# Residual and row normalization of a hyperbolic graph layer: fused per tile, with the statistics instruction

### Which function is being tuned?

```python
def _layernorm(x, axis=-1, eps=1e-05):
    m = jnp.mean(x, axis=axis, keepdims=True)
    v = jnp.var(x, axis=axis, keepdims=True)
    return (x - m) / jnp.sqrt(v + eps)
...
    def _L1_gnn_ref(x, adj, weight, bias):
...
        support_t = adj @ x_tangent
        h = proj(expmap0(support_t, C_IN), C_IN)
        xt = jax.nn.relu(logmap0(h, C_IN))
        return proj(expmap0(xt, C_OUT), C_OUT)
    x = _layernorm(x + _L0_gnn_ref(x, adj, L0_gnn_W, L0_gnn_B), axis=-1)
    x = _layernorm(x + _L1_gnn_ref(x, adj, L1_gnn_weight, L1_gnn_bias), axis=-1)
    return x
```

### What does the change do?

It acts on the second half of a landing. The product of a row with its factor and the addition of the residual were two operations of VectorE on the whole 128 x 512 tile; they are now one scalar-tensor-tensor operation for each of its four 128 x 128 tiles. The mean and the variance were a sum, a scaling, a centring, a square on ScalarE and a second sum; they are now the statistics instruction and its aggregation, four of each. The row was then scaled in one operation; now four operations, one for each tile, subtract the mean and scale. The list of steps has two fewer on VectorE and one fewer on ScalarE, and the load of the next residual waits for the end of the sum instead of the end of the centring.

```diff
--- before.py
+++ after.py
@@ -107,8 +107,8 @@
 ROW_ENDS = [max(m for m, (q, _) in enumerate(LATE) if q == r) for r in range(NB)]
 
 
-LAND_VECTOR = (3, 9, 10, 12, 14, 15, 16, 17, 18, 20, 22, 23)
-LAND_SCALAR = (8, 11, 13, 19, 21)
+LAND_VECTOR = (3, 9, 10, 12, 14, 15, 16, 17, 20, 21)
+LAND_SCALAR = (8, 11, 13, 19)
 
 
 LAND_APART = 14
@@ -167,6 +167,8 @@
         center_sb = sb("center_sb", [P, P])
         c = sb("c", [P, 16])
         s = sb("s", [P, 32, T])
+        stats = sb("stats", [P, T, 6])
+        moments = sb("moments", [P, T, 2])
 
 
         with ExitStack() as first:
@@ -249,8 +251,7 @@
         relu_ready = sem("relu_ready")
         y_sq_ready = sem("y_sq_ready")
         relu_sq_ready = sem("relu_sq_ready")
-        y_dev_ready = sem("y_dev_ready")
-        dev_sq_ready = sem("dev_sq_ready")
+        y_sum_ready = sem("y_sum_ready")
         y_norms_ready = sem("y_norms_ready")
         y_roots_ready = sem("y_roots_ready")
         y_arg_ready = sem("y_arg_ready")
@@ -380,7 +381,7 @@
                     pool.wait_ge(y_o_ready, i + 1)
                     load_sums(i + 2)
                 if i + 1 < NB:
-                    pool.wait_ge(y_dev_ready, i + 1)
+                    pool.wait_ge(y_sum_ready, i + 1)
                     pool.dma_start(x_in[:, :, :], x1_blocks[i + 1]).then_inc(y_xin_loaded, 16)
                 pool.wait_ge(y_ready, i + 1)
                 pool.dma_start(out_blocks[i], row[:, :, :]).then_inc(out_stored, 16)
@@ -512,11 +513,8 @@
                     act.wait_ge(y_arg_ready, i + 1)
                     nc.scalar.activation(q(13), q(12), ACT.Exp, scale=-2.0).then_inc(y_tanh_ready, 1)
                 if stage == 3:
-                    act.wait_ge(y_dev_ready, i + 1)
-                    nc.scalar.activation(sq[:, :, :], row[:, :, :], ACT.Square).then_inc(dev_sq_ready, 1)
-                if stage == 4:
                     act.wait_ge(y_var_ready, i + 1)
-                    chained(nc.scalar.activation(q(1), q(0), ACT.Ln, scale=1.0 / P, bias=LN_EPS),
+                    chained(nc.scalar.activation(q(1), moments[:, :, 1].unsqueeze(1), ACT.Ln, bias=LN_EPS),
                             i * 2 + 4 + 2 * NB)
                     nc.scalar.activation(q(2), q(1), ACT.Exp, scale=-0.5).then_inc(y_rstd_ready, 1)
 
@@ -598,13 +596,6 @@
                 buf = wt[n % NX][:, :, :]
                 dve.wait_ge(e_ready, n + 1)
                 v.scalar_tensor_tensor(buf, pair[n % NA][:, :, :], 1.0, buf, ALU.is_lt, ALU.mult).then_inc(w_ready, 1)
-
-            def refined_rstd():
-
-                v.tensor_scalar(q(30), q(0), 1.0 / P, LN_EPS, ALU.mult, ALU.add)
-                link(v.scalar_tensor_tensor(q(31), q(2), -0.5, q(2), ALU.mult, ALU.mult))
-                link(v.tensor_tensor(q(30), q(30), q(31), ALU.mult))
-                link(v.scalar_tensor_tensor(q(3), q(30), 1.5, q(2), ALU.add, ALU.mult))
 
             def lift(i, k, early_sums=2):
 
@@ -822,26 +813,33 @@
                     mark(v.tensor_tensor(q(18), q(15), q(11), ALU.mult))
                 if stage == 6:
                     after_mark()
-                    link(v.tensor_tensor(x1_t[:, :, :], x1_t[:, :, :], wide(18), ALU.mult))
                     dve.wait_ge(y_xin_loaded, (i + 1) * 16)
                     if i > 0:
                         dve.wait_ge(out_stored, i * 16)
-                    mark(v.tensor_tensor(row[:, :, :], x1_t[:, :, :], x_in[:, :, :], ALU.add))
+                    for t in range(T):
+                        ins = v.scalar_tensor_tensor(row[:, t, :], x1_t[:, t, :], s[:, 18, t:t + 1], x_in[:, t, :],
+                                                     ALU.mult, ALU.add)
+                    ins.then_inc(y_sum_ready, 1)
                 if stage == 7:
-                    after_mark()
-                    link(v.tensor_reduce(q(3), row[:, :, :], AX, ALU.add))
-                    mark(v.tensor_scalar(q(1), q(3), -1.0 / P, None, ALU.mult))
+                    dve.wait_ge(y_sum_ready, i + 1)
+                    for t in range(T):
+                        ins = v.bn_stats(stats[:, t, :], row[:, t, :])
+                    link(ins)
+                    for t in range(T):
+                        ins = v.bn_aggr(moments[:, t, :], stats[:, t, :])
+                    ins.then_inc(y_var_ready, 1)
                 if stage == 8:
-                    after_mark()
-                    v.tensor_tensor(row[:, :, :], row[:, :, :], wide(1), ALU.add).then_inc(y_dev_ready, 1)
+                    dve.wait_ge(y_rstd_ready, i + 1)
+                    v.tensor_scalar(q(30), moments[:, :, 1].unsqueeze(1), LN_EPS, None, ALU.add)
+                    link(v.scalar_tensor_tensor(q(31), q(2), -0.5, q(2), ALU.mult, ALU.mult))
+                    link(v.tensor_tensor(q(30), q(30), q(31), ALU.mult))
+                    mark(v.scalar_tensor_tensor(q(3), q(30), 1.5, q(2), ALU.add, ALU.mult))
                 if stage == 9:
-                    dve.wait_ge(dev_sq_ready, i + 1)
-                    v.tensor_reduce(q(0), sq[:, :, :], AX, ALU.add).then_inc(y_var_ready, 1)
-                if stage == 10:
-                    dve.wait_ge(y_rstd_ready, i + 1)
-                    refined_rstd()
-                if stage == 11:
-                    v.tensor_tensor(row[:, :, :], row[:, :, :], wide(3), ALU.mult).then_inc(y_ready, 1)
+                    after_mark()
+                    for t in range(T):
+                        ins = v.tensor_scalar(row[:, t, :], row[:, t, :], moments[:, t, 0:1], s[:, 3, t:t + 1],
+                                              ALU.subtract, ALU.mult)
+                    ins.then_inc(y_ready, 1)
 
 
             state["base"], state["count"] = PRE_LINKS + NB * LIFT_LINKS, 0
```

More of the change, by code:

```diff
@@ L833, in land @@
-                    mark(v.tensor_scalar(q(1), q(3), -1.0 / P, None, ALU.mult))
-                if stage == 8:
-                    after_mark()
-                    v.tensor_tensor(row[:, :, :], row[:, :, :], wide(1), ALU.add).then_inc(y_dev_ready, 1)
-                if stage == 9:
-                    dve.wait_ge(dev_sq_ready, i + 1)
-                    v.tensor_reduce(q(0), sq[:, :, :], AX, ALU.add).then_inc(y_var_ready, 1)
-                if stage == 10:
-                    dve.wait_ge(y_rstd_ready, i + 1)
-                    refined_rstd()
@@ L843, in land @@
-                if stage == 11:
-                    v.tensor_tensor(row[:, :, :], row[:, :, :], wide(3), ALU.mult).then_inc(y_ready, 1)
+                    dve.wait_ge(y_sum_ready, i + 1)
[5 more added lines that the diff above has]
+                    ins.then_inc(y_var_ready, 1)
+                if stage == 8:
+                    dve.wait_ge(y_rstd_ready, i + 1)
[3 more added lines that the diff above has]
+                    mark(v.scalar_tensor_tensor(q(3), q(30), 1.5, q(2), ALU.add, ALU.mult))
@@ L847, in _ @@
+                if stage == 9:
+                    after_mark()
+                    for t in range(T):
+                        ins = v.tensor_scalar(row[:, t, :], row[:, t, :], moments[:, t, 0:1], s[:, 3, t:t + 1],
+                                              ALU.subtract, ALU.mult)
+                    ins.then_inc(y_ready, 1)
             state["base"], state["count"] = PRE_LINKS + NB * LIFT_LINKS, 0
```

### Where does the old version spend its time?

The page is one execution under the profiler, slowest core; times in us unless marked ns, Lnnn a source line. Parts: engine busy times, 40 slices in busy tenths (PEclk is TensorE's granted clock), DMA queues, the critical chain, the costliest instruction groups (busy, mean ns, idle before and its releaser), DMA issues.

```text
span 1935.0 us, 14332 instructions
## 1 busy us (share of the span) xinstructions
PE 1795.3 (93%) x4893; PEld 893.9 (46%) x4893; DVE 1678.4 (87%) x1886; ACT 1648.2 (85%) x1377; POOL 76.5 (4%) x126
## 2 busy tenths in 40 slices
PE   5877778798999999999999999999999999999995
PEld 3432323343444444444444444444444566666663
DVE  6999999999998999999989898999896487877787
ACT  7999999999999999999999999999993365545553
POOL 0000000000000000000000000000000000000001
PEclk9999999999999999999999999999999999999998
DMA  7555556585867676767667666676767999999992
GB/s 308 196 187 195 204 221 230 209 321 206 316 228 290 227 269 219 275 254 260 227 237 259 227 227 241 234 257 230 273 217 276 332 365 373 354 380 358 377 365 105
DMA packets 76217, 509.45 MB, mean 263 GB/s; under 512 B 9328, under 2 KB 10224, under 8 KB 18032
## 3 DMA queue, kind: packets, MB, share of 16 engines
q1 hardware_dynamic: 66384, 476.54, 66.7%
q0 software_dynamic: 9760, 31.99, 4.6%
HBM read 492.50 MB, written 15.99 MB: 263 GB/s over the span
## 4 chain that ended last, share of the span: by engine, by line
PE 50%; ACT 25%; DVE 19%; issue 4%; DMA 2%; SPq 0%; POOL 0%; ACTq 0%; DVEq 0%
PE acc L882 21%; PE acc L900 9%; ACT wt L417 8%; ACT wt L423 7%; ACT wt L411 7%; PE acc L965 7%; DVE wt L594 5%; PE acc L912 5%; DVE wt L600 4%; DVE pair_lo L774 3%; PE acc L955 3%; PE acc L957 2%; PE acc L956 2%; DMA pair<-in_adj 2%; ACT pair_hi L482 1%
## 5 line engine op out<-in xcount | busy, mean ns | idle before, releaser
L882 PE MATMUL acc<-wt,msg 128*128 128x512 f32 x2048 | 932.4, 604 | 98.9 <-DVE wt L600 98.8
L882 PEld LDWEIGHTS acc<-wt,msg 128*128 128x128 f32 x2048 | 389.2, 193 | 611.6 <-issue 479.5
L594 DVE SCALAR_TENSOR_TENSOR wt<-pair,wt 128x2048 f32<-128x2048 f32 x256 | 585.9, 2288 | 94.7 <-ACT wt L417 94.7
L600 DVE SCALAR_TENSOR_TENSOR wt<-pair,wt 128x2048 f32<-128x2048 f32 x256 | 584.5, 2284 | 0.0
L411 ACT ACTIVATE wt<-pair 128x2048 f32<-128x2048 f32 x256 | 485.3, 1896 | 22.9 <-DMA pair<-in_adj 17.9
L423 ACT ACTIVATE wt<-wt 128x2048 f32<-128x2048 f32 x256 | 485.1, 1895 | 1.7 <-DVE wt L594 1.7
L417 ACT ACTIVATE wt<-wt 128x2048 f32<-128x2048 f32 x256 | 485.0, 1894 | 0.0
L774 DVE TENSOR_TENSOR pair_lo<-pair,pair_hi 128x1024 fp32r<-128x1024 f32 x172 | 207.8, 1219 | 86.2 <-ACT pair_hi L482 84.8
L900 PE MATMUL acc<-pair,tan 128*128 128x512 f32 x496 | 223.0, 593 | 0.0
L482 ACT ACTIVATE pair_hi<-pair 128x1024 fp32r<-128x1024 f32 x172 | 172.7, 1048 | 31.7 <-DMA pair<-in_adj 17.1
L912 PE MATMUL acc<-other,tan 128*128 128x512 f32 x432 | 194.2, 593 | 0.0
(11 more groups left out here) (156 smaller groups left out, 710.9 us busy)
## 6 DMA issues: line engine op xcount, KB each, us to landing
pair<-in_adj SPq DMA_DIRECT2D x396, 1024.0 KB, 5.3
other<-in_adj SPq DMA_DIRECT2D x54, 1024.0 KB, 6.9
early_sums<-part POOLq DMA_DIRECT2D x29, 256.0 KB, 5.8
part<-early_sums POOLq DMA_DIRECT2D x29, 256.0 KB, 6.4
x_in<-in_x_cols POOLq DMA_DIRECT2D x16, 256.0 KB, 3.4
tan<-in_x_cols SPq DMA_DIRECT2D x4, 1024.0 KB, 13.1
x_rows<-row POOLq DMA_DIRECT2D x16, 256.0 KB, 5.6
x_in<-x_rows POOLq DMA_DIRECT2D x16, 256.0 KB, 6.4
```

Of the source, the lines that this page charges most:

```text
L594: v.scalar_tensor_tensor(buf, pair[n % NA][:, :, :], 0.5, buf, ALU.subtract, ALU.mult).then_inc(z_ready, 1)
L600: v.scalar_tensor_tensor(buf, pair[n % NA][:, :, :], 1.0, buf, ALU.is_lt, ALU.mult).then_inc(w_ready, 1)
L882: last = mm(acc0[odd][:, :], msg[:, b, t, :], wt[(i * NB + b) % NX][:, t, :], start=(b == 0 and t == 0), stop=(b == NB - 1 and t == T - 1))
```

### How long did it take before?

| | |
|---|---|
| time, median of 3 runs | 1936.39 us (1936.19 to 1937.47) |
| time of the profiled execution | 1936.81 us |
| its span | 1935.0 us |
| PE busy | 1795.3 us (93%) |
| DVE busy | 1678.4 us (87%) |
| ACT busy | 1648.2 us (85%) |
| POOL busy | 76.5 us (4%) |
| chain that ended last, by engine | PE 50%, ACT 25%, DVE 19%, issue 4%, DMA 2% |
| from 1800 to 1900 us, share of the DMA engines' time | 0.94, 359 GB/s |

### What was predicted before the run?

Late-stage DMA (0.94 busy) and PE (no gap) were taken to bound the kernel, hiding most landings. Last landing 1.3 us, the one before about 1.4, perhaps 0.3 earlier: 3.0 us less, 1933.4 us, range 1931.3 to 1936.0.

### Faster or slower?

New time over old: 0.9937, so faster.

The changed kernel takes 1924.07 us in the median (1923.98 to 1925.2, 4 runs), the kernel before 1936.53 us beside it: 12.5 us less, a ratio of 0.9937 (95% interval 0.9923 to 0.995). The forecast was 1933.4 us.

A forecast was written before the change was run, and what follows sets the result against it.

The forecast's parts named there:

- what the landings gain or lose inside the stream of blocks is hidden: Late stage: thirteen or fourteen of sixteen landings lie behind the stream of blocks, so their gain or loss in VectorE's time is hidden.
- the tail: Behind the last products: last landing from the factor on 6.3 to 5.0 us, reduction before it about 1.4 us earlier.
- VectorE's spare 17%: Late stage: VectorE has 17% to spare while PE runs without a gap and DMA is busy for 0.94.
- Factor and residual: Last landing: the fused product with the factor and residual addition fall from 1.45 to 1.15 us.
- statistics and aggregation: Last landing: replacing sum, centring, square and second sum, they cut 3.0 us to 1.6 us.
- the root: Last landing: the root stays at 1.15 us.
- the scaling: Last landing: the final scaling, now four operations, grows from 0.7 to 1.1 us.
- the last landing's reduction: Last landing: comes about 1.4 us earlier, as ScalarE no longer waits for the previous landing's square and second sum.
- The delay of 0.5 us: Landing before the last: its longer statistics hold the last row's sum back by 0.5 us.
- VectorE's own saving in a landing: Each landing from the factor on: VectorE's cost goes from 4.8 to about 4.4 us, nearly nothing saved.
- The danger that was named: Twelve landings: statistics keep VectorE about 0.8 us longer, TensorE loses half a microsecond each, 1942 us; slower given 0.07.

### Why was the prediction wrong?

**What failed: the step that what the landings gain or lose inside the stream of blocks is hidden.** The forecast counted 3.0 us, nearly all of it behind the last products. The change gave 12.5 us (1936.5 to 1924.1 us). Call "stream" the time from VectorE's first operation of the first landing to its first operation of the last one, and "tail" what follows up to VectorE's last operation. The stream went from 392.7 to 383.1 us, 9.6 us less, where the forecast had at most 0.3 us; the tail went from 15.7 to 12.7 us, 3.0 us less. The step rested on three averages of the late stage: TensorE busy for all of 100 us, the DMA engines for 0.94 of it, VectorE only for 83%. All three misled.

- *TensorE's busy time.* It was 337.6 of 340 us before and 339.5 us after, yet the second kernel put 1261 matmuls into that time and the first 1233. In the fourth row's landing the same 36 products took 9.33 us before and 8.57 us after; a product behind a late low part was booked with 0.45 to 0.50 us instead of 0.39 us, so most of the delay was counted as busy time. The Trainium skill, "Perfetto Trace Analysis", Identifying the Most-Contended Engine, says that matmul busy time is no good measure of how close TensorE is to its limit and names the busy time of weight loads among what to use instead. The trace agrees: weight loads were busy 224.8 us of the 340 before and 231.3 us after.
- *The DMA share.* It was 0.97 before and after, while the rate rose from 367 to 374 GB/s. The transfers weren't what set the pace, for the queue that issues them waited 322 us in the late stage (1530 to 1900 us) of the kernel before for TensorE to free a buffer:

```profile
SPq L334 <- PE acc L957: 207.8, 80, 3.7
SPq L334 <- PE acc L965: 114.4, 37, 3.1
```

  The same section of the Trainium skill says of DMA to go by the use of the HBM, since "16 DMA engines make occupancy misleading". Here the rate moved by 2% where the share did not move at all.
- *VectorE's spare 17%.* It lies elsewhere than the landings' work. Before the change, a landing's second half in the fourth row of blocks, from the factor on, took 12.5 us with only 0.84 us of idle time of VectorE in it. The chain of waits in the trace before had hinted at it: from 1530 to 1870 us, 13.3% of it ran over VectorE's low parts and 6.9% over ScalarE's high parts; after the change 1.7% and 0.6%. These shares are a sign and no measure of the gain: with one more pass of VectorE in each landing the changed kernel had 13.6% over the low parts again and lost only 2.4 us, and with factor and residual apart it lost 1.8 us at 1.4%.

**Main cause of the 12.5 us: ScalarE no longer stands in its fixed list behind VectorE's centring.** Each block that is split needs a high part from ScalarE, then a low part from VectorE, before TensorE can use it. The square had to wait for the centring, 66.0 us in 14 landings, and the high parts of the next blocks stood behind the square. In the fourth row it stood for 4.30 us; VectorE, which had no time to spare there, then found no high part and lost 0.51 and 0.33 us, and TensorE lost 0.76 us in the same stretch. With only that wait taken from the kernel before, the square reading a product that is ready earlier (so the variance is that of other numbers) and every operation kept, the kernel took 1929.8 us instead of 1936.7 us: 6.9 us. Of these, 5.2 us came in the stream, a little over half of its 9.6 us, and 1.6 us in the tail, where square and centring no longer stood in series. The reverse points the same way. With a pass of VectorE put where the centring stood, and a square on ScalarE that waits for it, the changed kernel took 1933.5 us, 9.4 us more, while a pass alone (two slots later), and the square released by the earlier statistics, each cost 2.4 us.

**The rest of the stream's gain** is VectorE's shorter time and the shorter list. In the fourth row the landing's operations from the factor on occupied VectorE for about 4.7 us before and 3.9 us after, from start to next start. A pass of 0.6 us put into each landing cost 2.4 us in all: 0.4 to 0.6 us in each of the four steps between the first five landings, 0.4 us in all the later ones. With the logarithm, root and scaling moved back by two slots alone, the changed kernel took 1925.7 us, 1.7 us more; with factor and residual as two passes again it took 1925.9 us, 1.8 us more. The load of the next residual, which the change issues earlier, played no part that the traces show: VectorE waited for it in neither kernel. These pieces don't add up as plain terms, since each uses the slack that another leaves; the runs give the size of each only with the others in place. Why one later step gained 2.5 us while some of its neighbours gained nothing or lost up to 0.9 us was not taken apart, and it stays open.

**What held: the tail.** That the last landing from the factor on would fall from 6.3 to 5.0 us was nearly so; it fell to 4.7 us. Factor and residual came out at 1.17 us (forecast 1.15), statistics and aggregation at 1.32 us to the start of the logarithm (forecast 1.6), the root at 1.14 us (1.15), the scaling at 1.11 us (1.1). Ahead of the factor, the last landing's reduction was to come 1.4 us earlier, since ScalarE no longer waits for the square and second sum of the landing before; counted from the last row's sum it came after 4.4 us instead of 5.8 us, 1.4 us earlier. The delay of 0.5 us that the longer statistics of the landing before were to bring was smaller: from its factor to the last row's sum it took 2.38 us instead of 2.25 us. The tail as a whole shrank by 3.0 us, where 2.7 us were forecast. The other thing that was too small is VectorE's own saving in a landing, put at 0.4 us and called nearly nothing; it was 0.8 us in the fourth row, because the statistics and aggregations took less than assumed.

**The danger that was named** was that the statistics keep VectorE 0.8 us longer in one slot and starve TensorE, up to 1942 us (a sum that also left out the 3.0 us gained at the end). It did not come. In the fourth row VectorE is held for 2.37 us from the factor to the end of the aggregations, where it was held for 2.25 us up to the end of the mean before: 0.12 us longer.

### What carries over to other kernels?

Where engines run fixed lists side by side, ask of every wait what stands behind it in the same list: a small side step that waits for a late operation can hold back the main stream, and moving that one wait was worth 6.9 us here without removing any work. Don't call a stage bound by TensorE or DMA because both are booked full. Look instead at who the load queue waits for (TensorE's buffers here, for 322 of 370 us), at work done in equal time, and at whether the chain of waits leaves TensorE in the steps that the change touches, as a sign that these steps count and not as the size of the gain. An average of spare time (17%) says nothing of a stretch of 12.5 us in which the engine rests for 0.84 us.

### What did the runs show of the hardware?

The forecast put a 128x128 statistics operation at about 0.29 us alone and 0.25 us in a row of four; measured were 281 ns as the mean of one and 0.91 us from the first of four to the start of the aggregations, 0.23 us each. An aggregation of 6 numbers took 157 ns, about as long as the 4-wide operations (155 to 178 ns), and four of them held VectorE for only 0.29 us in the stream, 0.07 us each where 0.12 us had been assumed. With a scalar read from memory a 128-wide f32 operation took 342 to 347 ns, and four followed each other in 1.17 us, dearer together than one 512-wide operation (0.69 us). In the tail the gain was therefore not that passes became cheaper, but that of six passes over the whole tile three went, and with them a trip to another engine: sum, centring, square and second sum took 3.03 us in series, statistics and aggregations 1.32 us.
